# A decoder layer on eight cores: one written-out order of pieces per engine, earlier decoding, and a third tile of keys weighed in half precision

### What does this kernel compute?

```python
def _L0_attn_ref(tokens, Wqg, Wkv, Wo, ls_iaw, ls_hws):      # 16 heads, DK 64, DV 128
    qg = _split_heads(tokens @ Wqg)
    kv = _split_heads(tokens @ Wkv)
    queries, gates = (qg[..., :DK], qg[..., DK:])
    keys, values = (kv[..., :DK], kv[..., DK:])
    queries, keys, values = (l2norm(queries), l2norm(keys), l2norm(values))
    sim = jnp.einsum('bhid,bhjd->bhij', queries, keys)
    r = 1.0 / (jnp.exp(ls_iaw) + 1.0)[None, :, None, None]
    attn = jnp.square(jax.nn.relu(1.0 - r * (1.0 - sim)))
    aggr = jnp.einsum('bhij,bhjd->bhid', attn, values)
    out = tanh_norm(aggr) * jnp.tanh(jax.nn.silu(gates))
    out = out * jnp.exp(ls_hws)[None, :, None, None]
    ...
    return out @ Wo
...
def _L0_xattn_ref(q, k, v, gamma):                            # 8 heads over the 256 rows
    ...
    qk = jnp.einsum('bhdq,bhdl->bhql', qh, kh) * scale
    sm = jax.nn.softmax(qk, axis=-1)
    ret = jnp.einsum('bhql,bhdl->bhdq', sm, vh)
    ...
    return gamma * ret
...
def _L0_ffn_ref(x, gate_up_packed, gate_up_scales, down_packed, down_scales):
    ...
    w_gu = _dequant_fp4(gate_up_packed, gate_up_scales, GROUP_SIZE)
    w_down = _dequant_fp4(down_packed, down_scales, GROUP_SIZE)
    gate_up = jnp.einsum('bsh,oh->bso', x, w_gu)
    gate, up = (gate_up[..., :I], gate_up[..., I:])
    h = jax.nn.silu(gate) * up
    y = jnp.einsum('bsi,hi->bsh', h, w_down)
    rms = jnp.sqrt(jnp.mean(y * y, axis=-1, keepdims=True) + EPS)
    return y / rms
x = _layernorm(x + _L0_attn_ref(...))
x = _layernorm(x + _L0_xattn_ref(x, ctx_2048, ctx_2048, L0_xattn_gamma))
x = _layernorm(x + _L0_ffn_ref(...))
```

### What does the change do?

- The step functions, gaps and slot tables go. Each engine, and the queue of transfers, has one written-out list of all its pieces (about 2,000 in all), which mixes the three parts; weights are also loaded in another order than they are used in. The waits stay with the pieces, some finer (by tile instead of by step).
- The first step projects slice by slice of the weights (project_slice) into six banks instead of two, and x is transposed ahead of the broadcast of the small scale vectors.
- A new region of 11,264 bytes a partition holds half of the decoded gate-up weights; their packed words are loaded in two halves, so that six chunks are decoded in attention steps 6 to 8 (before: three, in step 7).
- LTS goes from 2 to 3: three of four tiles of keys are weighed in half precision, in a ring of six. ScalarE computes both exponentials of such a tile for every unit (before, VectorE rounded those of the last unit).

In the lists, self_, cross_ and ffn_ stand for the three parts; cross_weigh(u, j) of an even head and a half-precision tile is empty.

```diff
 
         sizes = dict(x_parts=8192, w0=24576, w1=24576, wo=16384, stage=12288, raw=4096, squares=4096, qk=4096, v=8192,
-                     gate=8192, scores=16384, out=8192, out_t=4096, ctx=8192, stacks=16384)
+                     gate=8192, scores=16384, out=8192, out_t=4096, ctx=8192, stacks=16384,
+                     early=11264)
         self.regions = {k: stack.enter_context(nc.sbuf_tensor("r_" + k, [P, n // 4], F32)) for k, n in sizes.items()}
 
...
+        def project_slice(kind, t, kt):
+
+            pe.wait_ge(s_xT, t + 1)
+            pe.wait_ge(s_wlo, STAGE_NO["w", 0, kt, int(kind < 2)] + 1)
+            for n, (a, c) in enumerate(PASSES):
+                ins = nc.tensor.matmul(first_bank(kind, t)[:], xT[a][:, kt, t * P:(t + 1) * P],
+                                       w[0][:, c, kt, kind * 512:(kind + 1) * 512],
+                                       start=(kt == 0 and n == 0), stop=(kt == KT - 1 and n == 2))
+            if kt == KT - 1:
+                ins.then_inc(s_pp, 1)
+
         def transpose_qk(s, t, out):
...
@@ -319,8 +335,11 @@
             if s < B and kind == 0:
                 pe.wait_ge(s_xT, TT * b + t + 1)
 
-            if kind == 0:
-                after(pe, s_silu, TT * (s - 1) + t + 1)
+            if kind == 0 and s == 1:
+                pe.wait_ge(s_raw, t + 1)
+                pe.wait_ge(s_klo, t + 1)
+            elif kind == 0:
+                pe.wait_ge(s_silu, TT * (s - 1) + t + 1)
             else:
...
@@ -526,7 +506,8 @@
                     ins = nc.scalar.activation(att[:, pair, e, at], sim[e][:, at], ACT.Relu,
                                                bias=a_bias[:, jt, h:h + 1], scale=a_scale[:, jt, h:h + 1])
                 ins.then_inc(s_rel, 1)
-            gap(5)
+
+        def square(a, pair):
...
+        AHEAD = self.AHEAD = KT // 2
+
+        self.gu_pk = [mem.view(region, [P, AHEAD, words], I32) for region in ("ctx", "stage")]
+        self.dn_pk = mem.view("w0", [P, J, down_words], I32, at=2 * 2 * AHEAD * I)
+        self.gu_words = [mem.view(region, [P, AHEAD, I], U16) for region in ("ctx", "stage")]
+        self.dn_words = mem.view("w0", [P, J, D // 2], U16, at=2 * 2 * AHEAD * I)
         self.gu_scale = mem.sb("gu_scale", [P, 2, J, KT])
...
     LN_EPS = 1e-5
     SLOTS = HU * LT
-    T_AT = 8
-    W_AT = T_AT + 4
-    LTS = 2
+    LTS = 3
     TILES = HU * LTS
     W_RING = 2 * LTS
     PAIR = 2 * LT
...
-    w_lo = mem.view("v", [P, W_RING, L], F16, at=4096)
+    w_lo = sb("w_lo", [P, W_RING, L], F16)
...
-            dve.wait_ge(s_exp, SLOTS * u + j + 1)
-            nc.vector.tensor_copy(w_hi[:, ring(h, lt), :], wgt[:, h % 2, lt, :]).then_inc(s_whi, 1)
 
         def end_unit(f, what):
...
@@ -1375,46 +1162,35 @@
                 after(act, s_wd, (PAIR - LTS - 1) * (2 * u + j // PAIR - 1) + used)
             act.wait_ge(s_scT, SLOTS * u + j + 1)
             if lt < LTS:
-                if u < ROUNDED_BY_VECTOR:
...
+            self_load_x(0); self_load_weights(0); self_load_ls(); self_load_weights(1); self_load_weights(2)
+            self_load_weights(3); self_load_weights(4); self_load_weights(5); self_load_weights(6)
+            self_load_weights(7); self_load_weights(8); self_load_x(1); self_load_weights(12)
+            self_load_scales(); self_load_weights(11); self_load_weights(9); self_load_weights(10)
+            self_load_weights(13); cross_load_ctx(0); self_load_weights(14); self_load_weights(15)
+            self_load_weights(17); self_load_weights(16); cross_load_ctx(1); self_load_weights(18)
+            self_load_weights(21); cross_stack_ctx(0, 0); self_load_weights(19); self_load_weights(22)
...
+            self_transpose_x(0, 0); self_transpose_x(0, 1); self_project_slice(2, 0, 0); self_broadcast_ls()
+            self_project_slice(1, 0, 0); self_project_slice(0, 0, 0); self_project_slice(2, 1, 0)
+            self_project_slice(0, 1, 0); self_project_slice(1, 1, 0); self_project_slice(2, 0, 1)
+            self_project_slice(0, 0, 1); self_project_slice(0, 1, 1); self_project_slice(2, 1, 1)
+            self_project_slice(1, 1, 1); self_project_slice(2, 0, 2); self_project_slice(1, 0, 1)
+            self_project_slice(0, 0, 2); self_project_slice(1, 1, 2); self_project_slice(2, 1, 2)
+            self_project_slice(0, 1, 2); self_project_slice(1, 0, 2); self_project_slice(0, 0, 3)
+            self_project_slice(0, 1, 3); self_project_slice(1, 0, 3); self_project_slice(1, 1, 3)
+            self_project_slice(2, 0, 3); self_project_slice(2, 1, 3); self_transpose_x(1, 0)
+            self_transpose_x(1, 1); self_transpose_scales(); self_transpose_qk(0, 0, False)
+            self_transpose_qk(0, 1, False); self_project(1, 0, 0); self_scores(0, 0); self_project(1, 0, 1)
+            self_project(1, 1, 0); self_scores(0, 1); self_aggregate(0, 0); self_project(1, 1, 1)
+            self_project(1, 2, 0); self_aggregate(0, 1); self_transpose_qk(1, 0, False); self_project(1, 2, 1)
+            self_transpose_qk(1, 1, False); self_project(2, 0, 0); self_project(2, 0, 1); self_scores(1, 0)
...
+            self_project(6, 2, 0); self_aggregate(5, 1); cross_weigh(3, 12); self_project(6, 2, 1)
+            self_transpose_qk(6, 0, True); self_project(7, 0, 0); self_project_out(4, 0, 0)
+            self_project_out(4, 1, 0); self_project_out(4, 1, 1); self_project_out(4, 1, 2); cross_weigh(0, 8)
+            self_transpose_qk(6, 1, True); self_project(7, 0, 1); self_project_out(4, 1, 3)
+            self_project_out(4, 0, 1); self_project_out(4, 0, 2); self_scores(6, 0); cross_weigh(2, 8)
+            self_project_out(4, 0, 3); self_project(7, 1, 0); self_scores(6, 1)
+            self_transpose_o(5, 0, True, None); self_project(7, 1, 1); self_transpose_o(5, 1, True, None)
+            self_aggregate(6, 0); self_project_out(5, 0, 0); self_project_out(5, 1, 0)
+            self_project_out(5, 0, 1); self_project_out(5, 0, 2); self_project_out(5, 1, 1)
+            self_project_out(5, 1, 2); self_project_out(5, 0, 3); self_transpose_qk(7, 0, True)
+            self_project_out(5, 1, 3); self_project(7, 2, 0); self_aggregate(6, 1); self_project(7, 2, 1)
+            self_transpose_qk(7, 1, True); self_scores(7, 0); self_scores(7, 1); self_aggregate(7, 0)
+            self_transpose_o(6, 0, True, None); cross_scores(0, 0); cross_scores(0, 1)
+            self_transpose_o(6, 1, True, None); cross_scores(0, 2); self_project_out(6, 0, 0)
+            cross_scores(0, 3); cross_scores(0, 4); cross_weigh(3, 10); self_project_out(6, 1, 0)
+            cross_scores(0, 5); cross_scores(0, 6); self_aggregate(7, 1); cross_scores(0, 7)
+            self_project_out(6, 1, 1); cross_scores(0, 8); self_project_out(6, 0, 1); cross_scores(0, 9)
+            self_project_out(6, 0, 2); cross_scores(0, 10); self_project_out(6, 1, 2); cross_scores(0, 11)
+            cross_scores(0, 12); self_project_out(6, 1, 3); self_project_out(6, 0, 3); cross_scores(0, 13)
...
+            cross_weigh(2, 12); self_project_out(7, 1, 3); cross_scores_T(0, 5); cross_scores(1, 9)
+            cross_scores_T(0, 6); cross_weigh(0, 1); cross_weigh(0, 3); cross_scores_T(0, 7)
+            cross_scores(1, 10); cross_scores(1, 11); cross_scores_T(0, 8); cross_scores_T(0, 9)
+            cross_weigh(0, 5); cross_scores(1, 12); cross_scores(1, 13); cross_weigh(0, 6); cross_weigh(2, 2)
+            cross_weigh(0, 7); cross_scores_T(0, 10); cross_scores_T(0, 11); cross_scores(1, 14)
...
+            self_x_low(0, 0); self_split(0); self_split(1); self_x_low(0, 1); self_factors(); self_split(2)
+            self_split(3); self_split(4); self_split(5); self_split(6); self_split(7); self_split(8)
+            self_sum_squares(0, 0); self_sum_squares(0, 1); self_keys_low(0, 0); self_sum_squares(0, 2)
+            self_norm_queries(0, 0); self_x_low(1, 0); self_keys_low(0, 1); self_norm_queries(0, 1)
+            self_x_low(1, 1); self_copy_qkT(0, 0); self_split(9); self_sum_squares(0, 3); self_copy_qkT(0, 1)
+            self_sum_squares(1, 0); self_keys_low(1, 0); self_split(10); self_split(11)
...
+            self_output(4, 0); self_split(40); self_residual(3); self_copy_qkT(5, 1)
+            self_aggregate_norm(4, 1); self_aggregate_scale(4, 1); self_output(4, 1); self_split(41)
+            fw.decode(dve, 0, 0); self_keys_low(6, 0); self_copy_oT(4, 0); self_sum_squares(6, 0)
+            self_keys_low(6, 1); self_split(42); self_sum_squares(6, 1); self_sum_squares(6, 2)
+            self_aggregate_sums(5, 0); self_aggregate_norm(5, 0); fw.decode(dve, 1, 0)
+            self_norm_queries(6, 0); self_sum_squares(6, 3); self_copy_oT(4, 1); self_split(43)
+            self_aggregate_sums(5, 1); self_aggregate_scale(5, 0); self_split(44); self_output(5, 0)
+            self_norm_queries(6, 1); self_copy_qkT(6, 0); self_keys_low(7, 0); self_sum_squares(7, 0)
+            self_copy_qkT(6, 1); fw.decode(dve, 2, 0); self_aggregate_norm(5, 1); self_norm_queries(7, 0)
```

(140 more changed lines are left out.)

1103 lines of the change are left out of this document (531 added, 572 removed).

### What does the profiler show before the change?

How to read it: one execution, slowest core, us unless ns; L and a number is a source line. 1 busy time by engine, 2 the same in 40 slices (tenths; PEclk the granted TensorE clock), 3 DMA queues, 4 the chain that set the end, 5 groups by cost and what they waited for, 6 DMA issues and landing times.

```text
span 483.9 us, 7384 instructions; the slowest of 8 cores (479.8 to 483.9 us)
## 1 busy us (share of the span) xinstructions
PE 403.7 (83%) x2448; PEld 219.8 (45%) x2448; DVE 348.3 (72%) x732; ACT 290.0 (60%) x622; POOL 220.2 (46%) x248
## 2 busy tenths in 40 slices
PE   1589996999999999999966683598797888999871
PEld 1134553555555455555644230134243545767440
DVE  0756577788778966757664679488899386878973
ACT  1665967668496764748362114286687677667561
POOL 9033336333343443434340205153686775757762
PEclk9998998999999999999985896799898999999997
DMA  7644232441404312005001000151000000000001
GB/s 175 208 141 109 67 107 78 132 121 28 136 35 152 81 64 76 1 6 114 1 14 50 3 0 1 51 150 47 1 0 2 0 1 1 1 1 0 24 24 43
DMA packets 15666, 27.20 MB, mean 56 GB/s; under 512 B 2824, under 2 KB 7304, under 8 KB 15500
## 3 DMA queue, kind: packets, MB, share of 16 engines
q1 hardware_dynamic: 15628, 26.72, 19.3%
HBM read 22.50 MB, written 1.05 MB: 49 GB/s over the span
## 4 chain that ended last, share of the span: by engine, by line
PE 51%; DVE 27%; ACT 7%; issue 6%; POOL 5%; DMA 3%; SPq 0%; POOLq 0%; ACTq 0%; DVEq 0%
PE bank L333 19%; PE bank L413 6%; PE bank L378 5%; PE bank L1679 4%; DVE c_mx L1483 3%; DVE r_w L697 3%; PE bank L1690 3%; PE bank L1286 3%; PE bank L1259 2%; PE bank L364 2%; DVE r_w L1039 2%; DMA r_out<-in_ls_hws 2%; PE bank L398 2%; DVE r_w L1048 1%; PE bank L1277 1%
## 5 line engine op out<-in xcount | busy, mean ns | idle before, releaser
L333 PE MATMUL bank<-r_w,r_x_parts 128*128 128x512 f16 x576 | 138.2, 391 | 4.8 <-DVE r_w L697 4.8
L333 PEld LDWEIGHTS bank<-r_w,r_x_parts 128*128 128x128 f16 x576 | 55.4, 100 | 70.2 <-issue 8.2
L1456 POOL TENSOR_TENSOR r_v<-r_scores,r_v 128x512 f16<-128x512 f32 x32 | 40.7, 1281 | 38.0 <-ACT r_scores L1380 29.1
L1483 DVE TENSOR_REDUCE c_mx<-bank 128x1 f32<-128x512 f32 x64 | 41.4, 682 | 17.5 <-PE bank L1259 17.1
L1679 PE MATMUL bank<-r_ctx,r_w 128*128 128x256 f16 x352 | 45.6, 272 | 7.0 <-DVE r_wo L1850 4.1
L413 PE MATMUL bank<-r_wo,r_out_t 128*128 128x512 f16 x192 | 45.6, 387 | 0.8 <-DVE r_out_t L716 0.8
L697 DVE SCALAR_TENSOR_TENSOR r_w<-r_stage,r_w 128x256 f16<-128x256 f32 x64 | 35.1, 604 | 14.9 <-ACT r_w L489 14.9
L1679 PEld LDWEIGHTS bank<-r_ctx,r_w 128*128 128x128 f16 x352 | 33.1, 98 | 24.5 <-issue 10.3
L633 POOL TENSOR_TENSOR a_rno<-a_ssq,a_neg_half 128x8 f32<-128x8 f32 x16 | 26.2, 1640 | 38.0 <-DVE a_ssq L725 37.6
L1380 ACT ACTIVATE r_scores<-bank 128x512 f32<-128x512 f32 x64 | 37.1, 594 | 8.6 <-PE bank L1277 8.2
L652 POOL TENSOR_TENSOR a_ari<-a_ass,a_neg_half 128x4 f32<-128x4 f32 x16 | 18.5, 1153 | 49.1 <-DVE a_ass L755 49.1
(11 more groups left out here) (170 smaller groups left out, 830.1 us busy)
## 6 DMA issues: line engine op xcount, KB each, us to landing
r_stage<-in_w_qg SPq DMA_DIRECT2D x16, 384.0 KB, 3.7
r_stage<-in_w_kv SPq DMA_DIRECT2D x16, 384.0 KB, 4.0
r_stage<-in_w_o SPq DMA_DIRECT2D x16, 256.0 KB, 2.8
r_stacks<-r_ctx SPq DMA_DIRECT2D x48, 32.0 KB, 1.9
r_stage<-in_gate_up_packed SPq DMA_DIRECT2D x2, 704.0 KB, 7.6
r_wo<-in_down_scales SPq DMA_DIRECT2D x1, 1408.0 KB, 13.7
xs<-in_x SPq DMA_DIRECT2D x2, 512.0 KB, 7.4
r_ctx<-in_ctx SPq DMA_DIRECT2D x4, 256.0 KB, 5.0
```

Of the source, the lines that this page charges most:

```text
L333: ins = nc.tensor.matmul(pp[t][:], xT[a][:, kt, b * T + t * P:b * T + (t + 1) * P], w[k % 2][:, c, kt, kind * 512:(kind + 1) * 512], start ...
L1456: nc.gpsimd.tensor_tensor(w_lo[:, n, :], wgt[:, h % 2, lt, :], w_hi[:, n, :], ALU.subtract).then_inc(s_wlo, 1)
L1483: nc.vector.tensor_reduce(mx[:, u % 2, j:j + 1], score[j % 2][:], AXX, ALU.max, negate=True).then_inc(s_mx, 1)
```

### What were the times without the change?

| what | value |
|---|---|
| time, median of 3 runs | 494.97 us (484.97 to 525.82) |
| profiled execution, own time | 485.64 us |
| span of its slowest core (all: 479.8 to 483.9) | 483.9 us |
| TensorE busy | 403.7 us, 83% |
| VectorE busy | 348.3 us, 72% |
| ScalarE busy | 290.0 us, 60% |
| GpSimd busy | 220.2 us, 46% |
| chain that ended last | TensorE 51%, VectorE 27%, ScalarE 7%, issue 6%, GpSimd 5%, DMA 3% |

### Faster or slower?

Change in run time: -4.2%.

The new kernel takes 464.7 us (median of 4 runs); the ratio to the kernel before is 0.958, with a 95% interval of 0.954 to 0.961. It is faster by 4.2%. One of its runs (491.7 us, with cores 4 to 7 at a mean clock of 0.80 to 0.81 beside 0.90 on the others) and two of four of the kernel before (495.0 and 525.8 us) were slow, and the ratio compares the others, at some 465 and 485 us.

The account below looks back on a forecast made before the run. TensorE was taken to bound the attention steps, with order deciding elsewhere. Gains of 6 (start), 12 (transition), 4 (cross stage) and 2 us (end) took 485.6 to about 462 us, put at 467 for spread; range 448 to 488 us.

Parts of the forecast that it names:

- the earlier decoding: Transition: six chunks of weights decoded there where three were; no price of its own, inside the 12 us counted.
- The start: First 48 us: x transposed first, slices projected into six banks; 6 of TensorE's 19.4 idle us gained.
- The attention steps: From 48 to 240 us: TensorE busy 186.6 of 192 us, so no order of pieces can win much.
- the clock of the transition (0.78): From 240 to 312 us: a fuller TensorE should lose less to the low clock; part of the 12 us.
- Transition, cross stage and end: Stretches from 240 us on: 12 us from finer spreading, 4 us in the cross stage, 2 us in the last 28.
- 12 + 4 + 2 = 18 us: Gains counted for the transition (12 of 27 us), the cross stage (4) and the last 28 us (2, an estimate).
- the whole cross stage: Cross stage: TensorE 6 us less, GpSimd and ScalarE more, VectorE less rounding and decoding; 4 us gained.
- The third tile in half precision: Cross stage: TensorE 18 us of tiles become 12; GpSimd gains 20 us of low parts, ScalarE 14 us of exponentials.
- the 85 that the prediction feared: Cross stage: ScalarE and GpSimd at some 85 of 96 us stretch it by 20 us and more; then 500 us.
- a little added for the spread of the times: Total: about 462 us raised to 467, since earlier times spread from 485 to 526 us, median 495.

### Why the kernel is faster, and where the prediction was right and wrong

**What the change brought.** The kernel went from 485.6 to 465.1 us in the profiled executions (spans 483.9 and 463.3 us). The main gain is the stretch of the 64 maxima of the cross scores, which went from 97.6 to 78.8 us. It has two causes of about the same size: VectorE, which computes the maxima, has three chunks of decoding less in the stretch, and it and TensorE wait less for each other. The windows over the maxima, the kernel before and then the new one (span of the window, busy TensorE, weight loads, VectorE, ScalarE and GpSimd, clock, DMA):

```profile
259.50:357.80 98.30, 74.64 (x351) 31.41 (x349) 78.55 (x133) 45.59 (x84) 38.34 (x31) 0.86 0.12 34
266.90:346.40 79.50, 70.51 (x395) 27.35 (x394) 71.02 (x123) 52.80 (x101) 50.77 (x42) 0.91 0.17 45
```

VectorE is busy 7.5 us less (78.6 to 71.0 us): its decoding of the gate-up weights there fell from 13.0 us for five chunks to 4.2 us for two. And it is idle 11.3 us less (19.8 to 8.5 us). That the decoding matters was shown by a run: with the three chunks decoded among the maxima again, and one more chunk moved behind them, the kernel took 477.5 instead of 464.7 us, and the stretch took 90.7 us, 11.9 us more. So the earlier decoding is worth 9 us (by the passes in the two traces) to 12 us (by this run, where the passes took 15.1 us) of the 18.8. The rest, 7 to 10 us, is left to the finer order; TensorE waited 3.5 us for maxima where it had waited 16.9, but no run took that apart.

**The start: right in size, and in its mechanism only by half.** The prediction counted 6 us for projecting slice by slice as weights arrive. The first relu of the attention scores, which ends the start, begins at 43.0 instead of 49.6 us, 6.6 us earlier. But the gain isn't that of the slices alone: with only them and their loads and splits added to the kernel before, the first relu came at 48.1 us on a core where it was at 48.0 before, since TensorE waited 9.1 us for VectorE.

**The attention steps: wrong.** The prediction took TensorE as full there, so that the order could win nothing, and left the stretch out of the sum. It lost 17.9 us (193.8 to 211.7 us from that first relu to the last product of the projections). The step that failed is that the clock would stay where it was: it read only the clock of the transition (0.78) as something the order could change. From 42 to 168 us the slowest core now stood at 0.81, where the kernel before had 0.99 from 48 to 168. At a full clock the same list is 4 us faster than the old one, so that the order could win a little there. When the kernel was started as before, the stretch took 189.5 us, 22.2 us less than the 211.7 us at the low clock, and the kernel took 459.8 us, so that the change would have been 5 us faster without its new start; and in the kernel with two half-precision tiles the cores at 1.00 had a span of 439.9 us beside 464.5 us of those at 0.81. By an estimate from these numbers (464.7 less 22 to 25 us) the new order with the new start would take some 440 to 443 us, had it kept the clock.

The windows of the new kernel's slowest core around the fall show what TensorE did before it:

```profile
12.00:18.00 6.00, 6.00 (x26) 2.55 (x25) 4.72 (x15) 3.06 (x9) 0.04 (x1) 1.00 0.76 201
18.00:30.00 12.00, 12.00 (x49) 5.16 (x47) 6.57 (x15) 5.66 (x14) 2.67 (x3) 0.83 0.63 189
30.00:42.00 12.00, 7.95 (x59) 4.39 (x60) 6.17 (x13) 7.62 (x15) 3.00 (x5) 0.63 0.22 63
42.00:168.00 126.00, 126.00 (x709) 68.66 (x706) 86.89 (x196) 86.28 (x193) 46.55 (x47) 0.81 0.32 90
168.00:180.00 12.00, 12.00 (x63) 5.29 (x62) 6.92 (x16) 6.89 (x19) 3.06 (x3) 0.83 0.36 109
180.00:240.00 60.00, 58.47 (x380) 32.17 (x379) 40.32 (x93) 32.21 (x66) 21.45 (x22) 1.00 0.14 36
```

TensorE is busy all of the time from 12 us, and in the stretch from 18 us the clock is 0.83. In 30 to 42 us, where TensorE is busy 8 of 12 us, some 7 us at 0.50 (1.2 GHz, the lower level) bring the mean to 0.63. Then it is 0.81, between the two levels (1.2 and 2.4 GHz), and it is back at 1.00 from 180 us on, with TensorE nearly as busy as before (58.5 of 60 us). Only cores 2 and 3 fell so early. On the six others the clock was 1.00 from 18 to 30 us, and it fell to 0.81 between 42 and 48 us, after the start, with TensorE busy 6.0 of 6 us; there it ended at about 206 us. The Trainium skill, in TensorE: Matmul & The Clock Gate, section Seeing it yourself, tells of a limit of 13/16 of the clock for a die once three of its cores run dense products, which it holds while the load lasts. The number agrees with 0.81. The rest agrees only in part: the kernel before kept 1.00 from 168 to 240 us with TensorE busy 72.0 of 72 us on all eight cores, and in the kernel with three chunks decoded late cores 0 and 1 stood at 1.00 from 60 to 200 us and cores 2 and 3 of the same die at 0.81.

What brings the low clock is shown only by halves. The new order with the old start didn't have it (1.00 on every core from 60 to 228 us, and no core's mean clock below 0.95 in four executions), and the old order with the new start didn't have it in its profiled execution. So it took both there, the sliced start and the new order behind it. That the density of the start is what matters is not shown: on six of eight cores the fall came only behind it. Which load it is that the chip answers to stays open.

**Transition, cross stage and end: right in kind, too small in size.** The prediction counted 12 + 4 + 2 = 18 us behind the last projection; it was 3.9 + 18.8 + 4.6 + 4.6 = 31.9 us. That a fuller TensorE would lose less to the low clock held: from 240 to 312 us the clock was 0.89 instead of 0.78. The terms that were mis-sized are those of the maxima and of the decoding, 18.8 us by themselves. The prediction named the earlier decoding without a price of its own, and counted 4 us for the whole cross stage. It didn't see that a chunk costs more beside a busy GpSimd: three passes of 0.58, 0.53 and 0.53 us with GpSimd idle, 1.53, 1.36 and 1.36 us with GpSimd at work. The Trainium skill, in SBUF — State Buffer, section Who interferes with whom, says that a VectorE instruction in a two-port mode and a GpSimd instruction take a shared pair of ports in turn, each for its whole length. The trace agrees, with 0.53 against 1.36 us for one pass, 0.83 us more, beside GpSimd instructions of 1.15 us. What shortened the stretch before the first maximum (3.9 us) and the end (4.6 us) no run took apart; both are as short, to 1 us, in every kernel here that has the new order.

**The third tile in half precision: of little use, too little to be told from nothing.** The prediction counted 6 us less on TensorE and feared 34 us more on GpSimd and ScalarE. Against the same kernel with two such tiles, on a core of the same low clock, TensorE is busy 8 us less (416.1 instead of 424.5 us), GpSimd 20 us more (236.5 instead of 216.3 us) and ScalarE 6 us more (298.7 instead of 292.7 us). From 312 to 408 us GpSimd and ScalarE are busy 81 and 79 us instead of 62 and 71, near the 85 that the prediction feared, and the stretch still got shorter (42.7 to 38.1 us from the last maximum to the last exponential). With two tiles instead of three in the new order the kernel took 467.2 us, with an interval that overlaps that of 464.7 us, and this last stretch took 38.1 to 42.3 us on its eight cores instead of 38.1 us.

**The sum.** The prediction gave 467 us, from 24 us of gain and a little added for the spread of the times. The gain came from other terms: 6.6 + 31.9 us gained and 17.9 us lost make 20.6 us. Two errors, one of 14 us too little gain behind the projections and one of 18 us too little loss in them, all but cancelled. That the total came so near to 467 us was luck.

### What carries over to other kernels?

Look for the pass whose duration depends on its neighbours: a pass of VectorE that takes 0.53 us with GpSimd idle and 1.36 us with GpSimd at work belongs in a stretch where GpSimd is idle. On a kernel for all eight cores, take a new start as a possible loss: read the granted clock of every core behind it, and price the steps that follow at that clock. And compare stretches between fixed instructions, as here from the first relu to the last projection product; the total alone would have hidden a loss of 18 us behind a gain of 38.

### What did the runs show of the hardware that was not expected?

- A granted clock of 0.81 that holds: on the slowest core of the new kernel from 42 to 168 us and on until about 179, on the six cores that fell later until about 206 us, although TensorE is as busy after it. From its beginning (about 19 us, or 43 to 46 us) to its end it lasted some 160 us on every core (on the two that fell early with 7 us at 0.50 in it). In four cores of one profiled execution it came, in the four others, with the same list, it didn't (spans of 460.9 to 464.5 and of 439.3 to 444.6 us).
- Two cores of a die can have it while the two others don't: cores 0 and 1 of the kernel with late decoding had spans of 445.5 and 451.0 us, cores 2 and 3 of 475.2 and 475.4 us.
- One pass of VectorE over 128 x 1408 values of 16 bits took 0.53 us with GpSimd idle and 1.36 us with GpSimd at work.
